# A token-routing transformer block on one core: the routing arithmetic of the early tiles in five parts, four row stores issued apart, and unread matmuls around the slot tables

### What is the reference?

```python
def reference(x, ...):                     # x: 4 x 1024 x 256, float32
    mod = (_silu(c) @ wmod).reshape(4, 6, 1, -1)
    sa, ca, ga, sb, cb, gb = (mod[:, n] for n in range(6))
    ga = (2 * (ga >= 0) - 1) * jnp.maximum(jnp.abs(ga), 0.25)
    gb = (2 * (gb >= 0) - 1) * jnp.maximum(jnp.abs(gb), 0.25)
    h = _layernorm(x, axis=-1) * (1 + ca) + sa
    x = x + ga * attention(h)              # 32 heads of 8, no softmax, group norm per head, output projection
    h = _layernorm(x, axis=-1) * (1 + cb) + sb
    x = x + gb * ffn(h)
    return x

def ffn(x):                                # 8 experts, the best 2 of each token, H=256, F=512, R=64
    gate_hidden = jnp.einsum('nh,erh->ner', x, W_A)
    scores = jnp.sqrt(jnp.sum(gate_hidden * gate_hidden, axis=-1))
    topk_scores, topk_idx = jax.lax.top_k(scores, 2)
    topk_w = jax.nn.softmax(topk_scores, axis=-1)
    g = jnp.einsum('ner,efr->nef', gate_hidden, W_B)
    up = jnp.einsum('nh,efh->nef', x, W_up)
    y = jnp.einsum('nef,ehf->neh', jax.nn.silu(g) * up, W_down)
    # weighted sum of each token's two experts
```

### What was edited?

Four edits. On ScalarE the wait for the row `gb_bc` and the first of four gate-row stores go ahead of `splits(0)`, and the other three are spread over the later work. On TensorE twelve 128x512 matmuls, whose result nobody reads, run after the counts, and two more ahead of each group of table matmuls but the first. The unread matmuls after the tables go from 20 to 22. On VectorE the six and five operations that find the best and second-best expert of the early tiles, which stood in one piece each, are cut into five parts, one after each of the steps TILES+1 to TILES+5.

```diff
@@ -70,7 +70,7 @@
 POOL_CONSTS = 9
 FAR = 1e30
 TURN_EXPERT = 6 + EXPERTS
-WARM = 20
+WARM = 22
 ZEROS_SET = 4
 STAT_MU, STAT_SQ, STAT_SCALE, STAT_SHIFT = 2, 8, 10, 12
 PAIRS = BATCH // 2
@@ -585,22 +585,22 @@
                         ins = act.activation(a_cn[:, b, j, :], a_cn[:, b, j, :], ACT.Copy, scale=stat[:, 6, b, j:j + 1])
                     ins.then_inc(att_ev["scaled"], 1)
 
+            act.wait_ge(gb_in, 16)
+            gate_rows(0)
             splits(0)
             keep_a(0)
             keep_a(1)
+            gate_rows(1)
             splits(1)
             keep_a(2)
             columns(0)
             splits(2)
+            gate_rows(2)
             keep_a(3)
             splits(3)
-            act.wait_ge(gb_in, 16)
-            for b in range(2):
-                gate_rows(b)
             deviations(0)
+            gate_rows(3)
             columns(1)
-            for b in range(2, BATCH):
-                gate_rows(b)
             deviations(1)
 
             def second_pass(b, k, have):
@@ -924,7 +924,15 @@
             pe.matmul(bank[6][:, 0:EXPERTS], ones_m[:], both[:, :, TILES - 1], start=True, stop=False)
             pe.matmul(bank[6][:, 0:EXPERTS], ones_m[:], under[:, :, TILES - 1], start=False, stop=True).then_inc(count_pe, 1)
 
+
+            def fill(n):
+                for n in range(n):
+                    pe.matmul(bank[0][:, :], wg_hi[:, 0:P], wg_hi[:, 0:512], start=True, stop=True)
+
+            fill(12)
             for g in range(GROUPS):
+                if g > 0:
+                    fill(2)
                 pe.wait_ge(rows_done, g + 1)
                 pe.wait_ge(ones_done, 2 * g + 2)
                 for j in range(GROUP):
@@ -933,10 +941,7 @@
                 ins.then_inc(table_pe, 1)
 
             pe.wait_ge(turn_step, TURN_EXPERT)
-
-            for n in range(WARM):
-                pe.matmul(bank[0][:, :], wg_hi[:, 0:P], wg_hi[:, 0:512],
-                          start=True, stop=True)
+            fill(WARM)
             pe.wait_ge(d_wlo, TILES)
 
             experts = []
@@ -1234,30 +1239,36 @@
 
 
 
-            def best(c, first, last):
+            def best(c, first, last, parts=(0, 1, 2)):
                 n = last - first
                 shape = [P, n, EXPERTS]
                 of = (ssum if c == 0 else rest)[:, first:last, :]
                 codes = code[:].unsqueeze(1).to_broadcast(shape)
-                then(dve.tensor_reduce(top[:, c, first:last], of, AX_X, ALU.max), top_done)
-                then(dve.tensor_tensor(coded[:, first:last, :], of, top[:, c, first:last].unsqueeze(2).to_broadcast(shape),
-                                       ALU.is_equal), top_done)
-                then(dve.tensor_tensor(coded[:, first:last, :], coded[:, first:last, :], codes, ALU.mult), top_done)
-                then(dve.tensor_reduce(first_code[:, c, first:last], coded[:, first:last, :], AX_X, ALU.max), top_done)
-                then(dve.tensor_tensor(pick[:, c, first:last, :], codes,
-                                       first_code[:, c, first:last].unsqueeze(2).to_broadcast(shape), ALU.is_equal), top_done)
-                if c == 0:
-                    then(dve.scalar_tensor_tensor(out=rest[:, first:last, :], in0=pick[:, 0, first:last, :], scalar=-FAR,
-                                                  in1=of, op0=ALU.mult, op1=ALU.add), top_done)
-
-            def best_early():
-                dve.wait_ge(scores_done, 1)
-                best(0, 0, EARLY)
-
-            def second_early():
-                best(1, 0, EARLY)
-
-            token_steps(dve, second_pass, 6, 1, {TILES + 1: best_early, TILES + 3: second_early})
+                if 0 in parts:
+                    then(dve.tensor_reduce(top[:, c, first:last], of, AX_X, ALU.max), top_done)
+                    then(dve.tensor_tensor(coded[:, first:last, :], of,
+                                           top[:, c, first:last].unsqueeze(2).to_broadcast(shape), ALU.is_equal), top_done)
+                if 1 in parts:
+                    then(dve.tensor_tensor(coded[:, first:last, :], coded[:, first:last, :], codes, ALU.mult), top_done)
+                    then(dve.tensor_reduce(first_code[:, c, first:last], coded[:, first:last, :], AX_X, ALU.max), top_done)
+                if 2 in parts:
+                    then(dve.tensor_tensor(pick[:, c, first:last, :], codes,
+                                           first_code[:, c, first:last].unsqueeze(2).to_broadcast(shape), ALU.is_equal),
+                         top_done)
+                    if c == 0:
+                        then(dve.scalar_tensor_tensor(out=rest[:, first:last, :], in0=pick[:, 0, first:last, :],
+                                                      scalar=-FAR, in1=of, op0=ALU.mult, op1=ALU.add), top_done)
+
+            def best_early(c, *parts):
+                def step():
+                    if c == 0 and 0 in parts:
+                        dve.wait_ge(scores_done, 1)
+                    best(c, 0, EARLY, parts)
+                return step
+
+            token_steps(dve, second_pass, 6, 1, {TILES + 1: best_early(0, 0), TILES + 2: best_early(0, 1),
+                                                 TILES + 3: best_early(0, 2), TILES + 4: best_early(1, 0, 1),
+                                                 TILES + 5: best_early(1, 2)})
 
 
             dve.wait_ge(scores_done, 2)
```

### What did one profiled run look like?

The page is one execution under the profiler, slowest core; times in us unless marked ns, Lnnn a source line. Parts: engine busy times, 40 slices in busy tenths (PEclk is TensorE's granted clock), DMA queues, the critical chain, the costliest instruction groups (busy, mean ns, idle before and its releaser), DMA issues.

```text
span 560.7 us, 12539 instructions
## 1 busy us (share of the span) xinstructions
PE 505.0 (90%) x3351; PEld 451.4 (81%) x3351; DVE 374.0 (67%) x1006; ACT 274.5 (49%) x651; POOL 293.0 (52%) x315
## 2 busy tenths in 40 slices
PE   3989998789999961789999999999999999999992
PEld 3765697557777741569999999999999999999981
DVE  4574756569999987826666666666666666666661
ACT  5684333247777731024554554554555555545540
POOL 1016512187777705425566656665565665656642
PEclk9899999989999986589999999999999999999998
DMA  8870657766566510023455545555455455455432
GB/s 249 258 226 16 189 163 205 241 180 192 184 193 187 169 56 7 5 78 75 88 107 94 94 98 96 92 100 97 89 103 96 89 103 95 90 104 94 89 49 28
DMA packets 55197, 66.84 MB, mean 119 GB/s; under 512 B 10380, under 2 KB 49296, under 8 KB 55128
## 3 DMA queue, kind: packets, MB, share of 16 engines
q0 software_dynamic: 16528, 29.82, 27.6%
q1 hardware_dynamic: 33784, 31.61, 18.8%
q10 hardware_dynamic: 4832, 4.72, 2.8%
HBM read 44.08 MB, written 22.17 MB: 118 GB/s over the span
## 4 chain that ended last, share of the span: by engine, by line
PE 58%; DMA 16%; DVE 12%; issue 7%; POOL 3%; ACT 2%; POOLq 1%; SPq 1%; DVEq 0%; ACTq 0%
DMA out<-y,dest 13%; PE ps L872 10%; PE ps L874 10%; PE ps L873 10%; PE ps L700 8%; PE ps L891 3%; PE ps L961 2%; PE ps L962 2%; PE ps L737 2%; POOL out L1554 2%; PE ps L832 2%; PE ps L765 1%; DMA x_more<-in_x 1%; PE ps L938 1%; DVE hd_lo L1194 1%
## 5 line engine op out<-in xcount | busy, mean ns | idle before, releaser
L1554 POOL DMA_INDIRECT out<-y,dest x71 | 112.7, 1587 | 47.4 <-DMA out<-y,dest 23.8
L1541 POOL DMA_INDIRECT rows<-h_rows,token x71 | 70.4, 992 | 94.2 <-ACT gate L676 83.6
L872 PE MATMUL ps<-wg_hi,h_hi 128*128 x284 | 89.6, 315 | 1.1 <-DVE h_lo L1347 1.1
L872 PE MATMUL ps<-wd_hi,act_hi 128*128 x284 | 85.6, 301 | 1.6 <-DVE act_lo L1363 1.5
L874 PE MATMUL ps<-wg_hi,h_lo 128*128 x284 | 83.7, 295 | 0.0
L873 PE MATMUL ps<-wg_lo,h_hi 128*128 x284 | 83.6, 294 | 0.0
L873 PE MATMUL ps<-wd_lo,act_hi 128*128 x284 | 79.6, 280 | 0.0
L874 PE MATMUL ps<-wd_hi,act_lo 128*128 x284 | 79.6, 280 | 0.0
L665 ACT ACTIVATE silu<-ps 128x512 f32<-128x512 f32 x71 | 42.4, 598 | 61.8 <-PE ps L962 61.8
L683 ACT ACTIVATE gt<-ps 128x128 fp32r<-128x128 f32 x71 | 19.7, 278 | 82.7 <-PE ps L700 82.7
L1363 DVE TENSOR_TENSOR act_lo<-ps,act_hi 128x512 fp32r<-128x512 f32 x71 | 49.1, 692 | 14.3 <-ACT act_hi L688 14.3
(11 more groups left out here) (238 smaller groups left out, 1214.3 us busy)
## 6 DMA issues: line engine op xcount, KB each, us to landing
stage_g<-in_wg SPq DMA_DIRECT2D x32, 208.0 KB, 3.4
xbuf<-in_x SPq DMA_DIRECT2D x48, 128.0 KB, 2.7
h_rows<-gb_bc ACTq DMA_DIRECT2D x4, 1024.0 KB, 12.3
out<-x2buf SPq DMA_DIRECT2D x32, 128.0 KB, 1.9
h_rows<-h SPq DMA_DIRECT2D x32, 128.0 KB, 2.2
stage_d<-in_wd SPq DMA_DIRECT2D x30, 128.0 KB, 2.4
x_more<-in_x SPq DMA_DIRECT2D x16, 128.0 KB, 3.7
rows<-h_rows,token POOLq DMA_INDIRECT x71, 3.4
```

Of the source, the lines that this page charges most:

```text
L872: pe.matmul(out_, hi, w_hi, start=first, stop=False)
L1541: pool.indirect_dma_start(rows[:, s % ROWBUFS, :], None, h2_dram, bass.IndirectOffsetOnAxis(ap=token[:, s:s + 1], axis=0))\
L1554: pool.indirect_dma_start(out, bass.IndirectOffsetOnAxis(ap=dest[:, s:s + 1], axis=0), y[:, s % YBUFS, :], None, compute_op=ALU.add).then_ ...
```

### How fast was the old version?

| what | value |
|---|---|
| median of 3 runs | 568.59 us (565.69 to 569.18) |
| profiled execution's own time, and its span | 562.49 us, 560.7 us |
| busy share of PE, DVE, ACT, POOL | 90%, 67%, 49%, 52% |
| granted clock, 60 to 90 us, 90 to 100, 100 to 110 | 1.00, 0.83, 1.00 |
| granted clock, 200 to 204 us, 204 to 208, 208 to 212, 212 to 216 | 1.00, 0.59, 0.98, 0.87 |
| granted clock, 216 to 240 us, 240 to 244, 244 to 550 | 0.50, 0.72, 1.00 |
| DMA busy share, 70 to 80 us, 80 to 90, 90 to 100, 100 to 110 | 0.59, 0.37, 0.99, 0.89 |
| issue to landing: a load of `stage_g`, a gate-row store, a gather of rows | 3.4 us, 12.3 us, 3.4 us |
| gate-row stores issued (two and two) | 88.24 us, 95.12 us |
| first transposes of gathered rows (L700) | 244.61 us |

### Faster or slower?

Change in run time: +1.9%.

The changed kernel takes 575.25 us (median of 5 runs, 572.31 to 578.89) against 565.69 us for the kernel before, timed beside it (5 runs, 561.62 to 569.18). The ratio is 1.0189, 95% interval 1.0151 to 1.0228: slower by about 10.7 us (1.9% of 565.69; the two medians themselves lie 9.6 us apart). The profiled execution took 575.25 us, its span 573.4 us.

What follows compares the result with a forecast made beforehand. A chain across engines was taken to set the time in each of three serial stretches ahead of an untouched expert stage. Attention +2.5, drain -2.5 and tables -2.0 sum to -2.0 us: 566.6 us, range 562 to 571.

Steps and rivals of the forecast that it cites:

- opening of the expert stage: After the tables: the 22 unread matmuls take about 4.7 us, not 6.90, and gathered rows no longer wait for them.
- attention term: Attention: ScalarE's wait for gb_bc and a store start TensorE's moments about 2.2 us later; counted as +2.5 us.
- drain term: End of second pass: about 0.8 us instead of 2.3 stands ahead of the first hd_lo; counted as -2.5 us.
- tables step: Tables: twelve unread matmuls lift the clock, two more fit per group, last group ends 0.6 us earlier; within the -2.0 us.
- strongest way to the slower side: Tables: clock at 0.50, a group costs 1.3 + 0.85 us of TensorE, about 4.5 us over eight groups; about 573 us.

### Why was the prediction wrong?

The forecast was 566.6 us, no change to speak of, as a sum of +2.5 us in the attention part, -2.5 us in the drain of the second pass and -2.0 us at the tables and the opening of the expert stage. Measured was a ratio of 1.0189, 10.7 us slower.

**Main cause.** Moving ScalarE's wait for the gate row ahead of its first splits, together with the early gate-row stores, costs 10.7 us. With that edit undone and all else left in, the kernel took 564.54 us, ratio 0.9999. With that edit alone, on the kernel before, it took 577.89 us, ratio 1.0245.

**The attention term, +2.5 us, was mis-sized; this is the step that failed.** It put TensorE's next batch of eight matmuls (`a_nc` by the Gram matrix) about 2.2 us later, for ScalarE's wait, and named the early stores in one sentence without a price. In the traces the stretch from the first split to the last xhat of the second pass grew by 11.0 us.

The wait: keep_a(0) starts 2.1 us after the row has landed (78.32 after 76.2 us), as counted. But TensorE also waits for VectorE, which first makes the low parts of three splits (1.59 us) and its copy a_nc (0.61 us), so that the batch starts at 80.01 us; counted from the first split it is 3.8 us late, not 2.2. And TensorE had stood for 3.90 us, the granted clock was 0.50 (1.2 GHz) when it resumed, and the batch took 3.41 us instead of 1.73, a cost that the prediction put at nothing. Together these are the 5.5 us by which keep_a(2) is late. With the wait and the first two stores early and the last two at their old place the trace shows the same 5.5 us. The medians show less: the wait by itself gives a ratio of 1.0042, 2.4 us, and with the first two stores early 1.0056, 3.2 us (0.7 to 5.6). So by the medians 2.5 us for the wait is near the mark and by the traces it is half; the profiled execution of the kernel before was 3 us under its median, and which is right stays open. Where 2.5 fits, it fits with two links of the chain left out, so that is partly luck.

The stores: with the last two early as well the ratio is 1.0189. What these two add is in the traces: one 1 MB store is issued at 90.42 us, the load of stage_g (the buffer in which the gate weights arrive) that the chain crosses is requested at 92.44 us and takes 5.19 us instead of 2.50, ScalarE waits 3.83 us for the load ahead of it and 0.46 us more for this one, the statistics behind it come late, TensorE is busy 0.90 us of the four from 96 to 100, the granted clock is 0.50 when it resumes, and eight matmuls of the last batch, which had not been on the chain, take 3.43 us on it. In the run with the last two stores at their old place that load took 2.67 us, and the step from keep_a(2) to the deviations was 8.71 us, not 11.23. The Trainium skill, "DMA: Bandwidth & Descriptors", section "Queues, rings and completion order", says that the queues of SyncE and ScalarE are rings on the same 16 DMA engines, which take turns between them; by that, a store issued by ScalarE slows a load issued by SyncE, and the trace agrees: 5.19 us beside the store, 2.67 without it.

**Why the two halves don't add up.** The early stores without the wait ahead of the splits gave a ratio of 0.9982, though their trace too shows slower loads (8.08 and 3.72 us). That the pair costs 1.9% in the changed kernel is measured. That the wait uses up the slack in which the loads could be late is my reading of the traces and was not isolated. The traces account for 5.4 us of what the last two stores add, as against 7.5 to 10.7 us by the ratios; the second-pass part of it, 1.6 us, falls where the clock was at 0.50 from 124 to 130 us, and was not isolated either. Which of the last two stores counts more was not separated by a run; the chain is already 2.7 us longer between keep_a(2) and the deviations at 99.96 us, ahead of the last store at 101.26 us.

**The drain term, -2.5 us, was right.** The best-expert arithmetic in five parts took 2.7 us off: last xhat to last square root 13.50 us instead of 16.22, 13.47 in both runs with the stores back, and 16.7 to 16.9 in three runs without the five parts. TensorE waited 1.52 us for the first hd_lo behind it (a low part that VectorE makes for the scores), not 3.09, and the clock, 0.59 from 204 to 208 us before, stayed at 1.00 through the drain (208 to 224 us after).

**The tables step failed.** It expected the twelve unread matmuls to lift the clock and each group, 0.65 us, and its two unread matmuls, 0.43 us, to fit within VectorE's 1.33 us. The twelve ran at 0.50 (228 to 233 us) and the clock rose as they ended (1.00 from 234 to 236), but TensorE then stood idle for 2.52 us ahead of the first group, and from 237 us on the clock was 0.50 until 253. At that level eight table matmuls and two unread ones take 2.0 us, VectorE waits, and the tables take 17.0 us instead of 13.2. That is the case which the prediction had named as its strongest way to the slower side, at 4.5 us; it measured 3.8. Its own figures, 2.15 us a group against 1.33 over the seven groups with unread matmuls ahead of them, give 5.7 us, so the 4.5 came near by luck: the groups came every 2.02 us, and before the change only the last four steps between groups took 1.33 us, the first three 1.6 to 1.8. With the two a group left out the tables took 13.24 us, at the same low clock, and the kernel 562.58 us, ratio 0.9946. The Trainium skill, "TensorE: Matmul & The Clock Gate", section "Wait — 56ns, not 53.3ns?", gives 426.7 ns from start to start for a matmul of 512 columns at 1.2 GHz; the trace agrees, with twelve in 5.13 us at 0.50, 428 ns each.

**The opening of the expert stage** gained 0.6 us (6.44 to 5.89 us from the finished table to the first transposes), less than counted: the 22 matmuls again began at clock 0.50 and took 6.35 us, not 4.7. With the stores back it took 6.20 us, and without the two a group 6.59, so the gain is not a steady one. Tables and opening together came to +3.2 us in the traces, where -2.0 us was counted.

### What carries over to other kernels?

A wait and a store that each look harmless in a stage may not be so together: once a wait has moved a chain back, ask which loads now come due under which stores, and price them at the slow landing that the trace shows. Work put into an engine's gaps to hold its clock has to be costed at the low clock first; if it does not fit there, it makes that engine the slowest of the stage. A pause that lets the granted clock fall costs twice, once as the wait and again as slow matmuls behind it.

### What did the runs show of the hardware that was not expected?

The clock did not rise in a stretch where TensorE's busy time was full. From 240 to 252 us of the changed kernel the engine is busy 4.00 of 4 us in each stretch, with eight small half-precision matmuls and two of 512 columns in turn, and the granted clock stays at 0.50. It rose only during the 22 of 512 columns that follow (0.80 from 252 to 256 us, 1.00 from 256).
